# Four expert layers on one core: the normalisation sums of half of the input's slabs, by GpSimd in place of TensorE and VectorE

### What is the reference?

```python
def _gn(v, G=4, eps=1e-05):
    B_, C_, H_, W_ = v.shape
    g = v.reshape(B_, G, C_ // G, H_, W_)
    m = jnp.mean(g, axis=(2, 3, 4), keepdims=True)
    s = jnp.var(g, axis=(2, 3, 4), keepdims=True)
    return ((g - m) / jnp.sqrt(s + eps)).reshape(v.shape)
...
x = x + _L0_conv_ref(_gn(x), L0_conv_w1, L0_conv_b1, L0_conv_w2, L0_conv_b2)   # gelu(xn @ w1[e] + b1[e]) @ w2[e] + b2[e]
x = x + _L1_conv_ref(_gn(x), L1_conv_wi, L1_conv_wo)
x = x + _L2_conv_ref(_gn(x), L2_conv_wi, L2_conv_wo)
x = x + _L3_conv_ref(_gn(x), L3_conv_w1, L3_conv_b1, L3_conv_w2, L3_conv_b2)
```

### Which lines change?

Jobs 2 and 3 no longer exist: the four slots on TensorE that spread their means and variances, and VectorE's x_deviations and x_variances for them, are gone. In their place GpSimd runs the routine that the later layers use (group_means, group_deviations), reading x_mv: group_means(0, 0) at the head of its work in group 1 and group_means(0, 1) at the head of group 3, ahead of the low parts of the second weight half; group_deviations where x_deviation stood, after those low parts and before normalising. The first pass also writes again the mean and the deviation of the first two groups, by the same formula.

```diff
--- before.py
+++ after.py
@@ -166,8 +166,8 @@
 
         PAIR_ORDER = [0, 4, 1, 5, 2, 6, 3, 7]
 
-        X_JOBS = [(0, 1, 0, 2), (1, 2, 0, 2), (0, 2, 2, 4), (0, 2, 4, 8)]
-        X_JOB_STATS = [2, 4, 8, 16]
+        X_JOBS = [(0, 1, 0, 2), (1, 2, 0, 2)]
+        X_JOB_STATS = [2, 4]
 
         block = ctx.enter_context(nc.Block())
 
@@ -278,9 +278,13 @@
 
             def group_means(layer, high):
 
-                pool.wait_ge(r_stats, S * (layer - 1) + (12 if layer == 1 and high == 0 else 8 + 8 * high))
+
+                if layer == 0:
+                    pool.wait_ge(x_stats, 8 + 8 * high)
+                else:
+                    pool.wait_ge(r_stats, S * (layer - 1) + (12 if layer == 1 and high == 0 else 8 + 8 * high))
                 a = 4 * high
-                nc.gpsimd.tensor_copy(g_mv[:, :, :, :], r_mv[:, :, a:a + 4, :])
+                nc.gpsimd.tensor_copy(g_mv[:, :, :, :], (r_mv if layer else x_mv)[:, :, a:a + 4, :])
                 pool.drain()
                 nc.gpsimd.partition_all_reduce(g_sum[:, :, :, :].rearrange("p h s t -> p (h s t)"),
                                                g_mv[:, :, :, :].rearrange("p h s t -> p (h s t)"), P, ADD)
@@ -328,6 +332,8 @@
             pool.wait_ge(x_taken, 3)
             normalise(0, 1)
             for g in range(G - 1):
+                if g in (1, 3):
+                    group_means(0, g // 2)
                 if g > 0:
                     lo_part(g, 1, w1_half, w1_rounded, w1_ready)
                     lo_part(g, 1, w2_half, w2_rounded, w2_ready)
@@ -342,10 +348,10 @@
                 if g == 0:
                     pool.wait_ge(x_taken, 4)
                 if g == 1:
-                    x_deviation(2)
+                    group_deviations(0)
                     pool.wait_ge(x_taken, 8)
                 if g == 3:
-                    x_deviation(3)
+                    group_deviations(1)
                     pool.wait_ge(x_taken, S)
                 normalise(g + 1, 0)
                 normalise(g + 1, 1)
@@ -434,14 +440,6 @@
                     spread_means(1)
                 if n == 5:
                     spread_vars(1)
-                if n == PER - 1:
-                    spread_means(2)
-                if n == PER + 9:
-                    spread_vars(2)
-                if n == 3 * PER - 1:
-                    spread_means(3)
-                if n == 3 * PER + 9:
-                    spread_vars(3)
 
 
         @block.scalar
@@ -648,10 +646,6 @@
                         x_statistics(m + i - 8)
                     if i in (12, 13):
                         turn_x(m + i - 10)
-                if g in (1, 3) and i == 4:
-                    x_deviations(2 + g // 2)
-                if g in (1, 3) and i == 10:
-                    x_variances(2 + g // 2)
                 if g > 0:
                     if g - 1 > 0 and i == 0:
                         evict(g - 1, 0)
```

### Where does the old version spend its time?

How to read it: one execution, slowest core, us unless ns; L and a number is a source line. 1 busy time by engine, 2 the same in 40 slices (tenths; PEclk the granted TensorE clock), 3 DMA queues, 4 the chain that set the end, 5 groups by cost and what they waited for, 6 DMA issues and landing times.

```text
span 1428.3 us, 15954 instructions
## 1 busy us (share of the span) xinstructions
PE 1409.4 (99%) x6229; PEld 1167.7 (82%) x6229; DVE 587.9 (41%) x945; ACT 729.4 (51%) x1156; POOL 629.3 (44%) x401
## 2 busy tenths in 40 slices
PE   7999999999999999999999999999999999999998
PEld 6887878888888888888888888888888888888886
DVE  6766542344433444433444333444334333234433
ACT  3555555555554544544544545445445555555553
POOL 3536263534734454245542545425543473354420
PEclk9999999999999999999999999999999999999999
DMA  9551111111111011211211111011010331232211
GB/s 210 106 99 60 59 50 39 60 30 59 60 32 56 31 59 59 60 30 31 73 45 59 44 46 60 30 59 59 30 59 30 89 88 40 80 89 68 81 30 30
DMA packets 119053, 85.01 MB, mean 60 GB/s; under 512 B 69681, under 2 KB 102593, under 8 KB 118977
## 3 DMA queue, kind: packets, MB, share of 16 engines
q1 hardware_dynamic: 116864, 83.46, 21.4%
q10 hardware_dynamic: 2112, 0.52, 0.3%
HBM read 75.58 MB, written 8.39 MB: 59 GB/s over the span
## 4 chain that ended last, share of the span: by engine, by line
PE 93%; issue 2%; POOLq 1%; POOL 1%; DVE 1%; ACT 1%; DMA 0%; DVEq 0%; SPq 0%; ACTq 0%
PE hid_ps L371 16%; PE hid_ps L373 16%; PE hid_ps L372 16%; PE out_ps L386 16%; PE out_ps L388 16%; PE out_ps L387 16%; POOL w_lo L262 1%; POOLq L268 0%; DMA blocks<-x 0%; POOL xn_lo L276 0%; POOLq L273 0%; POOLq L275 0%; ACT w_hi L464 0%; DVE resid L605 0%; ACT hid_ps L459 0%
## 5 line engine op out<-in xcount | busy, mean ns | idle before, releaser
L562 DVE TENSOR_TENSOR h_lo<-hid_ps,h_hi 128x512 fp32r<-128x512 f32 x512 | 354.0, 691 | 810.6 <-ACT hid_ps L459 810.3
L262 POOL TENSOR_TENSOR w_lo<-w_raw,w_hi 128x1024 fp32r<-128x1024 f32 x128 | 309.5, 2422 | 498.5 <-ACT w_hi L464 498.5
L371 PE MATMUL hid_ps<-xn_hi,w_hi 128*128 128x512 f32 x1024 | 398.7, 389 | 5.6 <-POOL w_lo L262 4.2
L386 PE MATMUL out_ps<-h_hi,w_hi 128*128 128x512 f32 x1024 | 399.0, 390 | 0.0
L373 PE MATMUL hid_ps<-xn_hi,w_lo 128*128 128x512 f32 x1024 | 398.4, 389 | 0.0
L372 PE MATMUL hid_ps<-xn_lo,w_hi 128*128 128x512 f32 x1024 | 398.4, 389 | 0.0
L388 PE MATMUL out_ps<-h_hi,w_lo 128*128 128x512 f32 x1024 | 398.4, 389 | 0.0
L387 PE MATMUL out_ps<-h_lo,w_hi 128*128 128x512 f32 x1024 | 398.3, 389 | 0.0
L458 ACT ACTIVATE h_hi<-hid_ps,b_cols 128x512 fp32r<-128x512 f32 x256 | 176.7, 690 | 328.1 <-PE hid_ps L373 328.1
L458 ACT ACTIVATE h_hi<-hid_ps 128x512 fp32r<-128x512 f32 x256 | 153.2, 598 | 351.9 <-PE hid_ps L373 351.9
L371 PEld LDWEIGHTS hid_ps<-xn_hi,w_hi 128*128 128x128 f32 x1024 | 192.2, 188 | 46.7 <-issue 5.0
(11 more groups left out here) (61 smaller groups left out, 309.9 us busy)
## 6 DMA issues: line engine op xcount, KB each, us to landing
w_raw<-w SPq DMA_DIRECT2D x128, 512.0 KB, 4.0
out<-blocks SPq DMA_DIRECT2D x64, 128.0 KB, 2.5
blocks<-x SPq DMA_DIRECT2D x28, 128.0 KB, 3.6
resid<-x SPq DMA_DIRECT2D x24, 128.0 KB, 4.6
x<-x SPq DMA_DIRECT2D x8, 128.0 KB, 4.9
blocks<-x ACTq DMA_DIRECT2D x4, 128.0 KB, 5.3
resid<-b SPq DMA_DIRECT2D x2, 32.0 KB
resid<-b SPq DMA_DIRECT2D x2, 8.0 KB
```

Of the source, the lines that this page charges most:

```text
L262: nc.gpsimd.tensor_tensor(lo, raw, hi.bitcast(F32), ALU.subtract).then_inc(ready, 1)
L371: nc.tensor.matmul(o, w1_hi[:, c, cols], hi, start=(c == 0), stop=False)
L386: nc.tensor.matmul(o, w2_hi[:, k, c, :], hi, start=(k == 0), stop=False)
L562: nc.vector.tensor_tensor(h_lo[:, n % LAG, :], hid_ps[:, n % LAG, :], h_hi[:, n % LAG, :].bitcast(F32), ALU.subtract).then_inc(h_ready, 1)
```

### How long did it take before?

| | |
|---|---|
| time, three runs | 1431.3 us median (1429.48 to 1431.55) |
| the profiled execution | 1430.09 us, span 1428.3 us, mean granted clock 0.997 |
| busy | TensorE 1409.4 us (99%), VectorE 587.9 (41%), ScalarE 729.4 (51%), GpSimd 629.3 (44%) |
| chain of waits that ended last | TensorE 93%, issue 2%, GpSimd 1%, VectorE 1%, ScalarE 1% |
| small matmuls on x_mv / x_dev | 8 + 8 matmul records, median 251 and 252 ns; those of job 2's means at 62.47 us |
| group 3 on GpSimd | low part of group 3's first w2 half made at 144.64 to 147.09 us; rstd of job 3 after 19.79 us of waiting for x_var of VectorE; normalising for group 4 begins at 187.35 us |
| TensorE at the beginning of group 4 | starts at 199.95 us |

### Faster or slower?

The edit hardly moved the run time (+0.41%).

| | before | with the change |
|---|---|---|
| time, median | 1431.25 us (1429.48 to 1431.55, 6 runs) | 1436.78 us (1435.95 to 1438.4, 6 runs) |
| ratio of the times | | 1.0041, 95% interval 1.0031 to 1.0052 |
| the profiled execution | 1430.09 us, span 1428.3 us | 1438.4 us, span 1436.6 us, clock 0.992 |

The kernel is 0.4% slower.

A forecast was written before the change was run, and what follows sets the result against it. TensorE was taken to bound the kernel, waiting in the layers only for GpSimd's low weights at groups 2 and 4. +4.2 +2.5 -1.5 -0.5 = +4.7 us on about 1430.6 gave 1435.3 us, range 1432.4 to 1438.0.

The forecast's parts named there:

- The main cause: Start of group 2: GpSimd's routine in group 1 delays normalising by 4.2 us, so TensorE's 2.7 us stall becomes about 6.9 us.
- The clock: Start of group 2: the 6.9 us stall probably lets the clock fall to 1.2 GHz, costing 2 to 3 us, taken as 2.5.
- the length of the routine's second part: GpSimd in group 1, after the two low parts: 16.2 us, taken from a later layer (472.84 to 489.06).
- Group 4: Start of group 4: GpSimd's chain from 147.1 ends near 185, 2.5 us before 187.4, so TensorE's 1.5 us stall goes.
- the small matmuls: On TensorE: about 0.5 us of them go; those before group 2 are hidden in its stall.
- The way to the other side: Clock stays at full speed through group 2's stall, leaving only +2.2 us, 1433 us, within 0.2%; chance of same 0.33.

### Why was the prediction right?

The kernel was forecast at 1435.3 us, within 1432.4 to 1438.0, slower by more than 0.2%; it took 1436.78 us against 1431.25, 0.41% more (interval 0.31 to 0.52%). The mechanism came as forecast, with some of its sizes off.

**The main cause, as forecast: GpSimd's routine in group 1 lies on the chain that starts group 2.** The routine sums across partitions twice, in two parts of 16 to 19 us. Before, GpSimd was idle for most of that time but had to wait for VectorE's variances until 97.3 us. Now it works from 64.8 us without waiting for another engine, is ready to normalise at 105.1 us instead of 98.2, and TensorE, which waits for the weights' low part at the end of this chain, begins group 2 at 117.5 us instead of 110.7: its wait grows from 2.7 to 9.9 us. With only the job in group 3 moved to the routine, the loss is gone and the kernel takes 1429.16 us against 1431.25 (ratio 0.9985, interval 0.9976 to 0.9994), so the whole loss comes from group 1.

**The clock, as forecast.** The forecast took 2.5 us for a stretch at the lower clock behind the longer stall. In the trace the granted clock falls from 1.00 to 0.50 (1.2 GHz) in the stall, and the first 16 matmuls of group 2 take 2.9 us more. With 34 needless matmuls in the stall, group 2 began no earlier but at a granted clock of 1.00, and from its start to the end 1315.4 us passed and not 1319.1. The Trainium skill's page "TensorE: Matmul & The Clock Gate" puts matmuls of 512 columns 426.7 ns apart at the lower clock and 215.7 at the higher, in "Wait — 56ns, not 53.3ns?"; the trace shows 427 and 227 ns: it agrees at the lower clock and lies 5% over the page at the higher. The extra time of the first 16 matmuls was 2.9 us with the change (9.9 us of stall), 2.4 with the loads moved (5.87 us for 3.50, 7.4 us of stall), 1.5 with VectorE's work moved (5.04 us, 8.8 us of stall) and 1.5 with 20 needless matmuls (4.95 us, 5.0 us idle): it does not follow the length of the stall. The same page of the Trainium skill says, in "Part 1: The HAM clock gate (the "warmup" mystery)", that the number of slow matmuls at a kernel's start varies between runs of one kernel. Each kernel here has one trace, so no run shows this for one kernel; the spread over the four kernels is in keeping with it.

**The term that was mis-sized: the length of the routine's second part.** It was put at 16.2 us, by one such part of a later layer in the trace before, where the six took 16.2 to 17.4 us. It took 19.1 us in the trace of the change; the start of group 2 was therefore forecast 4.2 us later and came 6.8 us later, with a stall of 9.9 us and not 6.9. In layer 0 the last input slabs are loaded meanwhile. With those loads moved behind it the second part took 16.2 us, and 16.4 in a second trace, and in the first of these group 2 began 4.2 us later than before when both are counted from group 0's second slab (115.17 less 42.18 us, against 110.70 less 41.92). With VectorE's transposes and statistics moved instead it took 17.7 us, no less than the 17.6 and 17.9 of two kernels in which they stayed. So over four traces it took 17.6 to 19.1 us with the loads beside it, and the 57 other second parts of all traces took 15.5 to 17.4 us.

**Luck in the number.** The spans of the traces differ by 8.3 us and the medians by 5.5, since the profiled execution of the change lies 1.6 us above its median and that of before 1.2 us below. In the trace with VectorE's work moved, with a second part of 17.7 us, the time from group 0's second slab to the end was 5.7 us over that of before (1392.1 us against 1386.4), near the difference of the medians. There group 2 began 5.6 us later, counted from that slab, and not 4.2, and the slow clock cost 1.5 us and not 2.5. If the typical execution of the change is of that kind, which is not shown, then the forecast of +4.7 us comes near +5.5 in part because two errors of its terms cancel.

**Group 4: half right.** TensorE's second wait for GpSimd, 1.5 us at the start of group 4, was forecast to vanish, and the small matmuls that fell away to give 0.5 us. The wait shrank to 0.5 us, as the routine with its two low parts took 38.9 us there (156.71 to 195.59) and not about 38. In two other traces it took 36.8 us and the wait vanished: with only the job in group 3 moved, where 2.3 us were gained from group 2 on, and with the change and the loads moved, where the delay of group 1 remained. The small matmuls gave 0.45 us, as forecast.

**The way to the other side** was that the clock would stay up through the stall. It fell in every trace with 5.0 us or more of idle time before group 2, and in one with 2.3 us of idle time behind 27 needless matmuls.

What stays open: how much the loads lengthen the routine in a typical execution (moving them shortened the trace's span by 3.6 us, but the median by 0.4); why these loads do so where other DMA traffic at a share of 0.5 does not; and what sets the slower start of the kernel that four of the traces show, all four with edits that act only later.

### What carries over to other kernels?

An engine that is idle for 20 us is not free for 20 us of work: what counts is when the last item of its in-order queue must be ready, and here a routine of two sums across partitions, 33 to 36 us in all, had 29 us left (64.8 to 98.2, less two low parts) between the end of one task and the start of the next that another engine awaited. The same routine placed two groups later, where 35 us were left by the same count (147.1 to 187.35, less two low parts), gained 0.15%. When a stall of TensorE grows from 3 to 7 us or more, price the slower clock behind it as well: here that was 1.5 to 2.9 us.

### What did the runs show of the hardware?

- GpSimd's sum across partitions took longer beside dense loads of x: the second part of the routine in group 1 took 16.2 and 16.4 us at a DMA share of 0.15 and 0.14, and 17.6, 17.7, 17.9 and 19.1 us at 0.88, 0.94, 0.88 and 0.81. At a share of 0.52 in the last layer, beside loads of weights and stores of the output, a second part took 15.5 us. Away from these loads the part varied from 15.5 to 17.4 us with no edit near it.
- A wait of 2.7 us of TensorE between 512-column matmuls left the granted clock at 1.00, and 1.5 us behind 34 matmuls of 128 columns did too; 2.3 us behind 27 such matmuls came with a clock of 0.69 in the window, and the first 16 matmuls took 1.6 us more. A short filler therefore isn't a sure guard.
- Needless fp32 matmuls of 128 columns, back to back at full clock, took 0.23 us each (20 in 4.6 us, 34 in 7.8 us).
- In eight traces with the same first 40 us of work, group 0's second slab started at 41.5 to 42.2 us in four, with a granted clock of 1.00 in the window from 24 to 28 us, and at 43.0 to 43.7 us in the other four, with 0.73 to 0.87. Group 0 itself started at 21.3 to 22.1 us in all; TensorE had waited 1.1 to 1.2 us for VectorE just before it in the first four and 1.8 to 2.2 us in the others. The difference of about 1.5 us, which no edit caused, is as large as most effects that were looked for.
